# Row maxima of the attention scores, two heads at a time in the two halves of TensorE's array

### What is the reference?

```python
def attention(x, w_q, w_k, w_v):            # the core of both layers
    scores = jnp.einsum('bhtd,bhsd->bhts', q, k) / jnp.sqrt(8)
    # layer zero: w = jnp.where(mask > 0, w, NEG), mask lower triangular
    probs = jax.nn.softmax(scores, axis=-1)
    return jnp.einsum('bhts,bhsd->bhtd', probs, v)

x = x + _L0_attn_ref(_layernorm(x, axis=-1), ...)
x = x + _L0_ffn_ref(_layernorm(x, axis=-1), ...)     # top 2 of 8 experts
x = x + _L1_attn_ref(_layernorm(x, axis=-1), ...)
x = x + _L1_ffn_ref(_layernorm(x, axis=-1), ...)     # fp4_linear: gate, up, down
```

### What was edited?

The maximum's scores are made over 64 stacked rows instead of 96 (eight of the nine blocks; the ninth, third part by third part, stays for the exponentials' scores only). Two heads of a slot are laid out in different halves of the 128 rows: heads 0 and 1 of a group begin at row 0, heads 2 and 3 at row 64 (their ninth block at row 0), with the maxima's rows at 96 or 32. One pair of matmuls makes the scores of heads j and j + 2 into two adjoining banks. The ring for VectorE becomes two pairs of banks, that for ScalarE three banks. In layer one VectorE takes the maxima of a pair in one instruction; in layer zero in two. TensorE issues the first pair of a slot behind the products of probabilities and values, ahead of the scores for exponentials of heads 2 and 3, and the second pair at the end of the slot. The copies into the stacks become 14 for each group instead of 6, those of the maxima 6 instead of 3. In layer one the feed-forward's up projection uses the pairs too.

```diff
--- before.py
+++ after.py
@@ -37,8 +37,11 @@
 HG = H // G
 VW = 32
 PARTS = 3
-STACK = PARTS * PARTS * D
-MAXROW = 96
+HALF = P // 2
+SLAB = PARTS * D
+MAX_ROWS = (96, 32)
+STACK_DMAS = 14
+MAX_DMAS = 2 * PARTS
 SCALE = float(D) ** -0.5
 MINUS_ONES = -(1.0 + 0xBF80 * 2.0 ** -23)
 MASKED = -1e30
@@ -62,6 +65,39 @@
         return self.ctx.enter_context(self.nc.semaphore(name))
 
 
+def stack_parts(sp, stacks, scratch, g, stacked):
+
+    for which, stack in enumerate(stacks):
+        for half in range(2):
+            slots = g * HG + 2 * half
+            base = which * PARTS * P * S + slots * S
+
+            def copy(row, part, step, blocks):
+
+                sp.dma_start(stack[row:row + blocks * D, slots:slots + 2, :].rearrange("p h t -> p (h t)"),
+                             bass.AP(scratch.tensor, base + part * P * S, [[step * P * S, blocks], [H * S, D], [1, 2 * S]])
+                             ).then_inc(stacked, 16)
+
+            for i in range(PARTS):
+                blocks = PARTS if half == 0 or i < PARTS - 1 else PARTS - 1
+                if which == 0:
+                    copy(HALF * half + SLAB * i, i, 0, blocks)
+                else:
+                    copy(HALF * half + SLAB * i, 0, 1, blocks)
+            if half:
+                copy(0, PARTS - 1, 0, 1)
+
+
+def stack_max(sp, stack, rowmaxT, g, max_rows):
+
+    for half in range(2):
+        slots = g * HG + 2 * half
+        for i in range(PARTS):
+            row, src = MAX_ROWS[half] + i, (2 * i + half) * 2 * TT
+            sp.dma_start(stack[row:row + 1, slots:slots + 2, :].rearrange("p h (t q) -> p (h t) q", q=P),
+                         rowmaxT[src:src + 2 * TT, :]).then_inc(max_rows, 16)
+
+
 def load_constants(nc, m, dram, NB):
 
     ctx = ExitStack()
...
@@ -251,8 +294,8 @@
 ST = STEP * TT
 TILE = 256
 LANES = 4
-S_BANKS = 3
-T_BANKS = 4
+S_PAIRS = 2
+T_BANKS = 3
 AHEAD = 9
 
 
@@ -271,12 +314,14 @@
         for s in range(first, last):
             for j in range(HG):
                 if j == HG // 2:
+                    if self.max_quad(s) is not None:
+                        use("s", ("max", self.max_quad(s), 0))
                     for key in self.due(middle, s):
                         use(ring_of[key[0]], key)
                 if self.exp_quad(s) is not None:
                     use("t", ("exp", self.exp_quad(s), j))
-                if self.max_quad(s) is not None:
-                    use("s", ("max", self.max_quad(s), j))
+            if self.max_quad(s) is not None:
+                use("s", ("max", self.max_quad(s), 1))
             for key in self.due(end, s):
                 use(ring_of[key[0]], key)
 
...
@@ -851,19 +889,21 @@
             def written(key):
 
                 dve.wait_ge(s_mm, at[key] + 1)
-                return s_banks[at[key] % S_BANKS]
-
-            def take_max(a, j):
+                return s_pairs[at[key] % S_PAIRS]
+
+            def take_max(a, pair):
                 b, quad = divmod(a, QUADS)
                 g, t = divmod(quad, TT)
-                bank = written(("max", a, j))
-                if t == 0 and j == 0 and b * G + g >= 2:
+                banks = written(("max", a, pair))
+                if t == 0 and pair == 0 and b * G + g >= 2:
                     dve.wait_ge(rowmax_step, 4 * (b * G + g - 1))
                 t = TT - 1 - t
-                c = j * TT + t
-                scores = bank[:, 0:keys(t)]
-                nc.vector.tensor_tensor_reduce(scores, scores, m["mask_rows_q"][:, S - keys(t):S], 1.0, LOWEST,
-                                               ALU.add, ALU.max, rowmax[:, g % 2, c:c + 1]).then_inc(s_read, 1)
+                for half in range(2):
+                    c = (pair + 2 * half) * TT + t
+                    scores = banks[:, half * S:half * S + keys(t)]
+                    last = nc.vector.tensor_tensor_reduce(scores, scores, m["mask_rows_q"][:, S - keys(t):S], 1.0, LOWEST,
+                                                          ALU.add, ALU.max, rowmax[:, g % 2, c:c + 1])
+                last.then_inc(s_read, 1)
 
             def read(kind, b, k):
                 bank = written((kind, b, k))
...
@@ -1527,23 +1554,25 @@
                     pe.wait_ge(t_read, p - T_BANKS + 1)
                 return t_banks[p % T_BANKS]
 
-            def scores_for_max(a, j):
+            def scores_for_max(a, pair):
                 b, quad = divmod(a, QUADS)
                 g, t = divmod(quad, TT)
-                h_ = g * HG + j
-                if t == 0 and j == 0:
-                    pe.wait_ge(stacked[g], 96 * (b + 1))
-                bank = s_bank(("max", a, j))
+                if t == 0 and pair == 0:
+                    pe.wait_ge(stacked[g], 16 * STACK_DMAS * (b + 1))
+                banks = s_pair(("max", a, pair))
                 t = TT - 1 - t
-                nc.tensor.matmul(bank[:, :], q_stack[b % 2][0:MAXROW, h_, t * P:(t + 1) * P],
-                                 k_stack[b % 2][0:MAXROW, h_, :], start=True, stop=True).then_inc(s_mm, 1)
+                for half in range(2):
+                    rows, h_ = slice(HALF * half, HALF * (half + 1)), g * HG + pair + 2 * half
+                    last = nc.tensor.matmul(banks[:, half * S:(half + 1) * S], q_stack[b % 2][rows, h_, t * P:(t + 1) * P],
+                                            k_stack[b % 2][rows, h_, :], start=True, stop=True)
+                last.then_inc(s_mm, 1)
 
             def scores_for_exp(a, j):
                 b, quad = divmod(a, QUADS)
                 g, t = divmod(quad, TT)
                 h_ = g * HG + j
                 if t == 0 and j == 0:
-                    pe.wait_ge(max_rows, 16 * PARTS * (b * G + g + 1))
+                    pe.wait_ge(max_rows, 16 * MAX_DMAS * (b * G + g + 1))
                 bank = t_bank(("exp", a, j))
                 nc.tensor.matmul(bank[:, :], k_stack[b % 2][:, h_, t * P:(t + 1) * P],
                                  q_stack[b % 2][:, h_, :], start=True, stop=True).then_inc(t_mm, 1)
...
@@ -1638,6 +1670,8 @@
                     if j == HG // 2:
                         if uses.exp_quad(s - 1) is not None:
                             probs_v(uses.exp_quad(s - 1))
+                        if a is not None:
+                            scores_for_max(a, 0)
                         for kind, b, k in due(MIDDLE, s):
                             if kind == "xnT":
                                 turned_rows(b)
@@ -1651,8 +1685,8 @@
                                 turned_hq(b, k)
                     if e is not None:
                         scores_for_exp(e, j)
-                    if a is not None:
-                        scores_for_max(a, j)
+                if a is not None:
+                    scores_for_max(a, 1)
                 for kind, b, k in due(END, s):
                     if kind == "qk":
                         project(b, k)
...
@@ -1758,22 +1792,22 @@
             def written(key):
 
                 dve.wait_ge(s_mm, at[key] + 1)
-                return s_banks[at[key] % S_BANKS]
-
-            def take_max(a, j):
+                return s_pairs[at[key] % S_PAIRS]
+
+            def take_max(a, pair):
                 b, quad = divmod(a, QUADS)
                 g, t = divmod(quad, TT)
-                bank = written(("max", a, j))
-                if t == 0 and j == 0 and b * G + g >= 2:
+                banks = written(("max", a, pair))
+                if t == 0 and pair == 0 and b * G + g >= 2:
                     dve.wait_ge(rowmax_step, 4 * (b * G + g - 1))
-                c = j * TT + TT - 1 - t
-                nc.vector.tensor_reduce(rowmax[:, g % 2, c:c + 1], bank[:, :], X_AXIS, ALU.max).then_inc(s_read, 1)
+                largest = rowmax[:, g % 2, :].rearrange("p (k i t) -> p i k t", k=2, t=TT)[:, pair, :, TT - 1 - t]
+                nc.vector.tensor_reduce(largest, banks[:, :].rearrange("p (k n) -> p k n", k=2), X_AXIS, ALU.max).then_inc(s_read, 1)
 
             def read(kind, b, k):
                 bank = written((kind, b, k))
                 if kind == "out":
                     n = b * G + k
-                    o = bank[:, :].rearrange("p (t j c) -> p t j c", t=TT, j=HG)
+                    o = bank[:, 0:S].rearrange("p (t j c) -> p t j c", t=TT, j=HG)
                     r = recip[:, :].rearrange("p (t j) -> p t j", t=TT)
                     if n >= 1:
                         dve.wait_ge(s_read, at[("out", *divmod(n - 1, G))] + 1)
...
@@ -1809,13 +1845,13 @@
                 last.then_inc(done, 1)
 
             for s in slots:
-                for j in range(HG):
-                    if j == HG // 2:
-                        for kind, b, k in due(MIDDLE, s):
-                            if RING[kind] == "s":
-                                read(kind, b, k)
-                    if uses.max_quad(s) is not None:
-                        take_max(uses.max_quad(s), j)
+                if uses.max_quad(s) is not None:
+                    take_max(uses.max_quad(s), 0)
```

(54 more changed lines are left out.)

57 lines of the change are left out of this document (32 added, 25 removed).

### What did one profiled run look like?

One profiled execution on the slowest core, in us unless ns is written; L12 is line 12 of the kernel. 1 busy time (PEld: TensorE's weight loads), 2 busy tenths in 40 slices (PEclk: granted clock), 3 DMA queues, 4 the chain that ended last, 5 costly groups with the idle time before them and its releaser, 6 DMA issues.

```text
span 2309.6 us, 44923 instructions
## 1 busy us (share of the span) xinstructions
PE 2015.9 (87%) x13438; PEld 1058.0 (46%) x13603; DVE 1620.3 (70%) x4772; ACT 1388.9 (60%) x3097; POOL 1059.7 (46%) x1777
## 2 busy tenths in 40 slices
PE   2999999999999839999649989999999999999984
PEld 1455455555555429999513333333333333333333
DVE  3888888887888533321138888888888888888854
ACT  0466666666666614444207777777777777777772
POOL 6433746537455240000265656555565655554222
PEclk7899999999999959999859999999999999999997
DMA  5232223222222024444222212112221211221100
GB/s 175 81 93 67 85 76 91 78 67 91 78 82 85 22 77 144 138 143 143 83 73 66 79 52 70 57 59 58 61 60 56 70 57 59 57 62 51 47 6 14
DMA packets 154335, 174.12 MB, mean 75 GB/s; under 512 B 38448, under 2 KB 122096, under 8 KB 153968
## 3 DMA queue, kind: packets, MB, share of 16 engines
q1 hardware_dynamic: 144464, 153.85, 22.4%
q0 software_dynamic: 8192, 16.79, 2.5%
q10 hardware_dynamic: 1440, 0.60, 0.1%
HBM read 120.30 MB, written 49.28 MB: 73 GB/s over the span
## 4 chain that ended last, share of the span: by engine, by line
PE 25%; DVE 13%; issue 6%; ACT 4%; POOL 2%; DMA 0%; another core or an unknown queue 0%; SPq 0%; ACTq 0%; DVEq 0%; POOLq 0%
PE bank L1560 8%; DVE l_rowmax L1770 7%; PE bank L1538 6%; PE bank L1548 5%; ACT l_probs L1679 3%; DVE l_h L1790 1%; PE bank L1593 1%; PE bank L1574 1%; DVE l_hq L199 1%; DVE l_hq L216 1%; DVE l_stats L1804 1%; PE bank L1631 1%; DVE l_hq L222 1%; PE bank L1621 1%; PE bank L1579 1%
## 5 line engine op out<-in xcount | busy, mean ns | idle before, releaser
L1770 DVE TENSOR_REDUCE l_rowmax<-bank 128x1 f32<-128x512 f32 x1024 | 642.4, 681 | 109.1 <-PE bank L1538 107.7
L1679 ACT ACTIVATE l_probs<-bank 128x512 f32<-128x512 f32 x1024 | 549.2, 606 | 134.8 <-PE bank L1548 124.3
L865 DVE CUSTOM_DVE_ANT_0 bank<-bank,mask_rows_q 128x512 f32<-128x512 f32 (+3 forms) x1024 | 475.9, 517 | 96.2 <-PE bank L625 89.2
L781 ACT ACTIVATE l_probs<-bank 128x512 f32<-128x512 f32 (+3 forms) x1024 | 388.5, 444 | 145.6 <-PE bank L637 138.7
L1538 PE MATMUL bank<-k_stack,q_stack 96*128 96x512 bf16 x1024 | 395.7, 388 | 77.3 <-DVE l_rowmax L1770 45.4
L1548 PE MATMUL bank<-q_stack,k_stack 128*128 128x512 bf16 x923 | 349.2, 382 | 2.0 <-ACT l_probs L1679 1.4
L625 PE MATMUL bank<-k_stack,q_stack 96*128 96x512 bf16 (+3 forms) x1024 | 314.1, 311 | 26.0 <-DVE l_rowmax L865 15.5
L1560 PE MATMUL bank<-l_probs,v_aug 128*32 128x512 f32 x2048 | 272.7, 605 | 29.5 <-ACT l_probs L1679 28.8
L635 PE MATMUL bank<-q_stack,k_stack 128*128 128x384 bf16 (+3 forms) x960 | 281.8, 300 | 0.2
L637 PE MATMUL bank<-mask_rows_k,ident_bf 128*128 128x128 bf16 x1024 | 220.2, 220 | 4.9 <-issue 0.6
L1174 ACT ACTIVATE experts_hT<-bank,experts_b 128x256 f32<-128x256 f32 x288 | 118.2, 470 | 159.8 <-PE bank L1136 159.7
(11 more groups left out here) (259 smaller groups left out, 3007.5 us busy)
## 6 DMA issues: line engine op xcount, KB each, us to landing
q_stack<-scratch SPq DMA_DIRECT2D x384, 96.0 KB
k_stack<-scratch SPq DMA_DIRECT2D x384, 96.0 KB
experts_w<-in_w SPq DMA_DIRECT2D x72, 256.0 KB, 2.4
scratch<-l_q_parts SPq DMA_DIRECT2D x32, 384.0 KB, 2.7
scratch<-l_k_parts SPq DMA_DIRECT2D x32, 384.0 KB, 2.9
experts_rows<-rows_in SPq DMA_DIRECT2D x72, 128.0 KB, 2.1
rows_out<-experts_y SPq DMA_DIRECT2D x72, 128.0 KB, 2.1
q_stack<-l_rowmaxT SPq DMA_DIRECT2D x384, 4.0 KB
```

The source lines that it names most:

```text
L781: nc.scalar.activation(probs[:, (a * HG + j) % PSLOTS, c0:S], bank[:, c0:S], ACT.Exp, scale=SCALE).then_inc(t_read, 1)
L865: nc.vector.tensor_tensor_reduce(scores, scores, m["mask_rows_q"][:, S - keys(t):S], 1.0, LOWEST, ALU.add, ALU.max, rowmax[:, g % 2, c:c + ...
L1679: nc.scalar.activation(probs[:, (a * HG + j) % PSLOTS, :], bank[:, :], ACT.Exp, scale=SCALE).then_inc(t_read, 1)
L1770: nc.vector.tensor_reduce(rowmax[:, g % 2, c:c + 1], bank[:, :], X_AXIS, ALU.max).then_inc(s_read, 1)
```

### What were the times without the change?

| | value |
|---|---|
| median of three runs | 2317.34 us |
| the profiled execution, its own time | 2311.35 us |
| its span | 2309.6 us |
| TensorE busy | 2015.9 us (87%) |
| VectorE busy | 1620.3 us (70%) |
| ScalarE busy | 1388.9 us (60%) |
| GpSimd busy | 1059.7 us (46%) |
| VectorE, maxima of layer one (L1770), mean of one | 681 ns |
| VectorE, maxima of layer zero (L865), mean of one | 517 ns and 140 ns for reading its accumulator |

### What was expected?

VectorE was taken to mostly set layer one's pace, and the issue queue to just saturate in layer zero at fixed issue cost. 2317 - 38 - 15 + 20 = 2284, stated as 2288 us for bursts, range 2225 to 2350.

### Faster or slower?

Run time went up by 5.3%.

The kernel after takes 2436.86 us (median of 8 runs, 2433.28 to 2444.25), against 2314.89 us for the kernel before in the same comparison: a ratio of 1.053, 95% interval 1.0512 to 1.0547. It is 122 us (5.3%) slower. The profiled execution has a span of 2427.6 us, 118.0 us more than before.

The account below looks back on a forecast made before the run.

Parts of the forecast that it names:

- the price of the issue queue, 20 us: Queue issuing the copies, layer zero: more issues per group were charged 20 us, against 25 us at fixed issue cost.
- half-size issues may be cheaper: Copy queue: smaller issues might cost less each, so 20 us was charged instead of 25 us.
- said to have room: Layer one's copy queue: its batches of 67 us were held to have room for over 48 us of issuing.
- near 11.5: Copy queue: issuing q, k and maxima copies would take near 11.5 us per group instead of 5.3.
- strongest other way: Layer zero: saturated issue queue and three exponential banks add 60 us against 35 gained, 2342 us; slower overall at 0.38.
- "38 us" from the merged reductions: VectorE, layer one: four reductions become two, saving 0.15 us a slot, 38 us over 256 slots, all counted.
- 15 for freed TensorE time: TensorE, layer one: of the time freed by paired matmuls, 15 us was counted as gain.
- spared two such steps, 0.43 us: TensorE, layer one: if the two halves run together, a slot is spared two matmul steps of 0.22 us, 0.43 us.

### Why was the prediction wrong?

**The main cause.** The change cuts the copies that fill the stacks from 6 issues a group to 14, and those of the maxima from 3 to 6, on one queue. In layer zero (looked at from 300 to 700 us) that queue is then without a wait 91% of the time, and it sets the pace: a batch, one of the 16 sequences, takes 52.3 us instead of 45.9. The maxima reach the stack late, and ScalarE waited 101.2 us for them where it had not waited before. With nothing but the copies cut in this way, the kernel before took 2433.12 us instead of 2314.09; with the issues reduced from 82 to 52 a batch, the changed kernel came down from 2436.86 to 2353.05 us.

**The step that failed: the price of the issue queue, 20 us.** The forecast took the queue's cost, if issues kept their cost, as 25 us, and charged 20 because "half-size issues may be cheaper". The cutting of the copies alone cost 119 us in the kernel before: 105.0 us in layer zero and 13.2 us in layer one, which was said to have room. That is the main miss, and it has two parts.

First, the smaller issues are hardly cheaper. Three q copies of 96 KB took 2.24 us before, 0.75 us each, and seven of 41 KB on average take 4.81 us, 0.69 us each; k went from 0.42 to 0.38 us, and the maxima rose from 0.61 to 0.68 us. A group costs 11.57 us and a batch 47.1 us. At unchanged cost the rows of the kernel before give 11.8 us a group (the forecast's "near 11.5" is a little low) and 48.0 us a batch. So this part is worth 1 us a batch, and the forecast had the amount of issuing nearly right.

Second, and this is most of the miss, the comparison with the batch time was too tight. The forecast set 48 us of issuing against a batch of 46.7 us and took only the difference. But the queue works in the order of its program and isn't filled to 100%: it waits for the written parts to land before it reads them back, for the stacks to be copied before the parts are written anew, and for each group's maxima. Those waits, 37.9 us in 400, are 5 us a batch. 47.1 + 5 is the 52 us seen, and over 16 batches the difference to 45.9 is the 101 us by which the layer grew. The forecast's strongest other way named a saturated queue, and priced it together with three exponential banks at 60 us; measured alone, the two cost 119 and 9 us.

**Layer one: "38 us" from the merged reductions.** The busy time is right: 642.4 us for 1024 reductions before, 607.7 us for 512 after, 34.7 us less. It did not become time. VectorE's idle time ahead of the maxima, as ended by the score matmuls, grew from 107.7 to 197.1 us. Of these 89 us, 32 are only moved, as the wait ahead of the reciprocals fell from 52.1 to 20.0 us. Layer one took 17.0 us more, where the forecast had 53 less (38, and 15 for freed TensorE time): 70 us apart. Some 13 us of this are the issues: layer one lost 13.2 us in the kernel before when only its copies were cut. Another 17.3 us are the place of the first pair. It stood behind the matmuls of probabilities and values, and when it was put ahead of them, in the kernel with fewer issues, layer one went from 1035.9 to 1018.6 us, 13.2 us less than before the change. The remaining 40 us stay open. The lost exponential bank cost layer one 7.0 us in the kernel before, and TensorE was relieved by less than forecast, as the next paragraph shows; nothing here tests the rest.

**TensorE's relief: "spared two such steps, 0.43 us".** The forecast has TensorE spared two steps of 0.22 us in each slot if the two halves run together. They do. The timeline of TensorE in the kernel after, layer one, undisturbed (x2 is two matmuls in the time given):

```profile
1512.22 0.61 PE L1577 MATMUL bank<-q_stack,k_stack 128*128 128x512 bf16 x2
1512.76 0.39 PE L1566 MATMUL pair<-k_stack,q_stack 64*128 64x512 bf16 x2
1513.08 0.61 PE L1577 MATMUL bank<-q_stack,k_stack 128*128 128x512 bf16 x2
1513.79 1.07 PE L1589 MATMUL bank<-l_probs,v_aug 128*32 128x512 f32 x8
1514.79 0.39 PE L1566 MATMUL pair<-k_stack,q_stack 64*128 64x512 bf16 x2
1515.11 0.60 PE L1577 MATMUL bank<-q_stack,k_stack 128*128 128x512 bf16 x2
```

Both matmuls of a pair are over in 0.39 us, as long as one alone. The Trainium skill, TensorE: Matmul & The Clock Gate, "Part 3: Packing small matmuls — row/col tiling", says that small matmuls placed on different tiles of the array run concurrently, and this trace agrees. But two full-array scores take 0.61 us, of which 0.39 is the last one's own time: the step from one to the next is 0.22 us. From the second of them to the pair it is 1512.76 - 1512.22 - 0.22 = 0.32 us, and from the pair to the next score 1513.08 - 1512.76 = 0.32 us. So a pair between scores adds 0.32 + 0.32 - 0.22 = 0.42 us. One behind the matmuls of probabilities and values adds 0.32 us, as what follows these starts 1.00 us after them with the pair and without (1514.79 - 1513.79; in the kernel before 1400.05 - 1399.05). That makes 0.74 us a slot instead of four steps of 0.22, 0.88 us: of 0.43 us, 0.14 are left in this stretch. What the relief was worth in time was not measured alone. The weight loads of the same stretch show how:

```profile
1512.22 0.11 PEld L1577 LDWEIGHTS bank<-q_stack,k_stack 128*128 128x128 bf16 x2 [0.23 <-issue]
1512.76 0.10 PEld L1566 LDWEIGHTS pair<-k_stack,q_stack 64*128 64x128 bf16 x2 [0.42 <-issue]
1513.08 0.31 PEld L1577 LDWEIGHTS bank<-q_stack,k_stack 128*128 128x128 bf16 x2 [0.23 <-issue]
```

At each change between halves and whole array the load starts together with its matmul (1512.76, 1513.08). In the kernel before, the load for the score at 1400.27 started at 1400.06, under the matmul before it:

```profile
1400.06 0.10 PEld L1538 LDWEIGHTS bank<-k_stack,q_stack 96*128 96x128 bf16 x1
```

The Trainium skill, TensorEngine Tiling (Array Packing), section "Key Properties", says: "Changing tiling mode (not just tile) drains the TensorE". The trace fits that rule: 0.32 us at a change against 0.22 us without one. No run here changed the number of such changes alone, so that the change of mode is what costs the 0.1 us is not shown, and its share of the total wasn't measured.

**The side cost of the shorter ring.** The forecast gave no separate price for three exponential banks; in the kernel before, alone, they cost 9 us.

**Issuing against moving.** In layer zero the queue was issuing nearly all the time (no wait during 91% of 300 to 700 us) with issues of 0.38 to 0.69 us, while the DMA engines were busy 23% of the stage; over the whole span the packets of this queue took 20.8% of their time. The Trainium skill, DMA: Bandwidth & Descriptors, section "Issuing engines are not separate DMA queues", says that the sequencer's time to initiate a DMA "is usually small relative to the DMA itself". For these small copies the measured shares are the other way round, and the measurement decides.

### What carries over to other kernels?

Count the issues on each DMA queue as one counts the busy time of an engine: number times measured duration, per round of the pipeline, plus the waits that its order forces on it; a queue that needs as much as the round takes already sets the pace. When a layout asks for more and smaller copies, check first whether they can be merged across groups. And when work is put into larger pieces for an engine with two buffers, place a piece ahead of the long stretch in which nothing new is made for it, not behind: here that was worth 57 us, once the queue no longer set the pace.

### What wasn't expected of the hardware

- A copy of less than half the bytes costs nearly the same issue time: 0.75 and 0.69 us for q, 0.42 and 0.38 us for k; and k copies of two groups at once cost 0.39 us each. The copies of q and k differ though their rows and bytes are equal; q's source repeats one part's rows three times, k's runs through three parts. Why q costs 0.3 us more was not tested.
- One issue for three rows of maxima takes 0.75 us (two in about 1.50 us), where three issues of one row take 0.68 us each: what these copies cost is set by their number and hardly by their rows.
- A pair of matmuls in the two halves of the array costs 0.32 us at each border to full-array matmuls, where a step among those is 0.22 us, so that two pairs alone among such matmuls save little over four full ones.
